# Second attention of a Flamingo-style block: scores issued in turn, VectorE's side work spread over three engines, and constant matmuls on TensorE

## The chip, the cores and the metric

The kernel runs on one NeuronCore of a Trainium2 chip. TensorE (PE) multiplies, VectorE (DVE), ScalarE (ACT) and GpSimd (POOL) do the elementwise work, and SyncE (SP) issues most transfers. The metric is the device time of one execution in microseconds (us), the median of several.

## The reference, cut to what matters

Four residual updates are made on `x` of shape (4, 256, 256). The change touches the end of the second one and all of the third, an attention over the context `ctx` of shape (4, 256, 64), with 32 query heads and 8 key/value heads of 8 channels:

```python
x = x + tanh(g_ffn[0])   * L0_ffn(layernorm(x))               # 4 of 32 experts for each token
x = x + tanh(g_xattn[1]) * L1_xattn(layernorm(x), ctx, ctx)
x = x + tanh(g_ffn[1])   * L1_ffn(layernorm(x))               # 32 experts and a shared one, dense

def L1_xattn(q, k, v):                 # B=4, S=256, KV=8, G=4, D=8
    scores  = einsum('bkgsd,bktd->bkgst', qh, kh) / sqrt(8)
    weights = softmax(scores, axis=-1)
    return einsum('bkgst,bktd->bkgsd', weights, vh)
```

## The kernel before, in words

The program has five stages: the first attention and the routing, the 63 expert blocks of the first feed-forward layer, the second attention, the routing of the last layer (it begins inside the attention), and the 34 dense blocks of the last layer. Only the attention, its prologue and the step into the dense blocks are touched.

Every engine runs its own instruction list in order and waits on semaphores. The order is written out by hand: the PE, DVE, ACT and POOL sections of the source each have a loop over the same 64 steps (`NSTEP`), 16 for each of 4 batches, and small tables (`STATS_AT`, `APPLY_AT`, `SPLIT_AT`, `QFLIP_AT`) say at which step side work stands.

A quad of four steps handles 8 of the 32 heads of a batch. Scores are computed twice. First come the scores with query tokens on the partitions (`s_mm`, L1089), and DVE takes their maximum over the keys (`unit_max`, L1578). PE transposes the maxima (`max_flip`), DVE writes them negated (`save_max`, L1586), and SP moves them by two small DMAs into a spare contraction row of `qS` (L347). Then come the scores with keys on the partitions (`st_mm`, L1115); the spare row subtracts the maximum. ACT takes the exponential of 128x1024 values (L692), and PE multiplies by the values (`av_mm`, L1135). A column of ones in `v1` gives the softmax sum. ACT copies the result out (`save_oq`), PE transposes it back (`o_flip`), and DVE divides, scales by tanh and adds it to `x` (`add_o`, L1593 to L1599).

The score matmuls contract over 32 rows only. Each uses one of the array's four groups of 32 rows, group `g`: in `st_mm` the groups are 0 and 1 for the first two steps of a quad and 2 and 3 for the last two; the two units of `s_mm` in a step use groups 0 and 1, then 2 and 3, in alternation.

Buffers in PSUM: banks 0 to 2 hold the `s_mm` scores (one unit of 128x512 in each), banks 4 and 5 hold the `st_mm` scores of one step, banks 6 and 7 the outputs, and bank 3 is the tray for all transposes. Since banks 4 and 5 are single, `st_mm` of a step waits for the exponential of the step before.

Side work on DVE: `combine(n)` adds the four routed expert rows of token tile n to `x` (four dependent operations, L1460); `ln_stats` and `ln_apply` are the layer norm, with its power on POOL (L375); `q_split` builds the split copies of the queries (L1569 to L1572) that `q_flip` transposes. Tiles 0 and 1 are combined ahead of the attention, the pairs 2 and 3, 4 and 5, and 6 and 7 in steps 0, 6 and 22.

Of the kernel before, what the change touches and what calls it, by code (L numbers as in the profile page):

```python
# [16 lines left out]
P = 128  # L17
# [37 lines left out]
def build(nc, x_d, ctx_d, ctxT_d, wkT_d, rows_d, router_d, ident_d, select_d, order_d, we_d, wc_d, w1_d, out_d, xs_d, ys_d,  # L55
          cw1_d):
    with ExitStack() as ctx:
# [54 lines left out]
        ones = sb("ones", [P, P], BF16)  # L112
        wkT = sb("wkT", [CD + 1, CD])
# [65 lines left out]
        with ExitStack() as scope:  # L179
# [3 lines left out]
            o_tok = scope.enter_context(nc.sbuf_tensor("o_tok", [P, 2, QH, HD], F32))  # L183
# [84 lines left out]
        STATS_AT, APPLY_AT = {0: 1}, {1: 1}  # L268
        SPLIT_AT = {1: 2, 3: 3}
        QFLIP_AT = {2: 4, 3: 5, 5: 6, 7: 7}  # L270
        for nb in range(2, NB):
            at = (nb - 2) * STEPS
            STATS_AT[at + 6], APPLY_AT[at + 8] = nb, nb
            SPLIT_AT[at + 13], SPLIT_AT[at + 17] = 2 * nb, 2 * nb + 1
            for k in range(4):
                QFLIP_AT[at + (15, 17, 19, 21)[k]] = 4 * nb + k

        QBANK = (4, 3, 4, 3)
# [8 lines left out]
        def _(sp):  # L287
# [30 lines left out]
            for n in range(4):  # L318
                load_y(n)
# [22 lines left out]
            for mq in range(4 * NB):  # L342
# [6 lines left out]
                if mq in (2, 3):  # L349
                    load_y(2 * mq)  # L350
                    load_y(2 * mq + 1)
# [15 lines left out]
        def _(pool):  # L367
# [58 lines left out]
            for b in range(NBLK):  # L426
                if b + XRING < NBLK:
                    fetch(b + XRING)
                if b >= 2:
# [7 lines left out]
                               ALU.add).then_inc(v_set, 1)  # L437
            ln_rstd(6, (0, 1))
            ln_rstd(7, (2, 3))
            for step in range(NSTEP):  # L440
                b, k = step // STEPS, step % STEPS
                if step in STATS_AT and step:
                    ln_rstd(6 + STATS_AT[step], (2 * STATS_AT[step], 2 * STATS_AT[step] + 1))
                if b == NB - 1 and k in (D_STATS, D_STATS + 1):
# [12 lines left out]

            w_low(0, 0)
# [14 lines left out]
        def _(sc):  # L473
# [179 lines left out]
            def q_save(u):  # L653

                n, jh = u // 2, u % 2
                sc.wait_ge(qT_ready, u + 1)
                src = bank[QBANK[u] if u < 4 else 3]
# [3 lines left out]
            def save_oq(qi):  # L661
# [4 lines left out]
                sc.activation(oq[:, qi % 2], bank[6 + qi % 2], ACT.Copy).then_inc(oq_saved, 1)  # L666
# [17 lines left out]

            for u in range(4):
                q_save(u)
            for step in range(NSTEP):
# [8 lines left out]
                if step % 4 == 1 and step > 4:  # L696
                    save_oq(step // 4 - 1)
# [27 lines left out]
        def _(pe):  # L725
# [85 lines left out]
            def x_flip(h):  # L811

                if h == 0:
                    pe.wait_ge(max_done, 32 * NB)
# [37 lines left out]
            def dispatch():  # L852

                pe.wait_ge(order_set, 3)
# [204 lines left out]
            def bank3_free():  # L1059

                pe.wait_ge(qT_saved, flips["q"])
# [673 lines left out]
```

## Time and profile before

| | us |
|---|---|
| three runs, median (lowest to highest) | 687.9 (686.64 to 689.93) |
| the profiled execution | 684.79 |
| its span | 683.0 |
| PE busy | 609.6 (89%) |
| DVE busy | 433.1 (63%) |
| ACT busy | 217.0 (32%) |
| POOL busy | 217.9 (32%) |

The page cuts the span into 40 slices of 17 us; each digit is a share in tenths:

```profile
PE   7678699999999999177798898887899999999996
DVE  5875632222222222378768778964788888888887
ACT  2562133333333333123446357653411111111110
POOL 1216756666666664300000000002222222222220
PEclk9855589999999999755658569976999999999999
```

The PEclk row is the granted TensorE clock: 9 is close to 2.4 GHz and 5 is 1.2 GHz. The slice with a PE digit of 1 is the gap between the expert blocks and the attention. The attention fills the slices after it, up to about 462 us, and the dense blocks the rest. TensorE is busy nearly everywhere by this measure, but a busy matmul at the low clock takes longer, so the busy share alone does not say how near to its best it is.

### The profile page before, as it was taken

How to read it: one execution, taken by the hardware profiler on the slowest of the kernel's cores; microseconds unless marked ns; L12 is line 12 of the kernel's file. 1: busy time of each engine (PE TensorE's matmuls, PEld its weight loads, DVE VectorE, ACT ScalarE, POOL GpSimd, SP SyncE). 2: the span in 40 equal slices, each digit the busy share in tenths (PEclk: the TensorE clock that was granted, in tenths of full speed). 3: DMA queues.
4: the chain of work that ended last, by engine and by line, in shares of the span. 5: the costliest groups of instructions: out<-in, count | busy, mean ns of one | idle time of the engine just before them, and what ended most of it. 6: DMA issues, size and time to landing. Idle time of an engine off the chain costs nothing.

```text
span 683.0 us, 11580 instructions
## 1 busy us (share of the span) xinstructions
PE 609.6 (89%) x3741; PEld 466.9 (68%) x3741; DVE 433.1 (63%) x1078; ACT 217.0 (32%) x427; POOL 217.9 (32%) x225
## 2 busy tenths in 40 slices
PE   7678699999999999177798898887899999999996
PEld 3477588888888888153344454444589999888896
DVE  5875632222222222378768778964788888888887
ACT  2562133333333333123446357653411111111110
POOL 1216756666666664300000000002222222222220
PEclk9855589999999999755658569976999999999999
DMA  9937022222223332310210000000143444433442
GB/s 331 432 168 247 21 80 87 92 86 87 91 85 88 91 85 64 121 57 1 64 62 2 2 1 3 3 1 15 57 145 132 141 136 133 138 135 134 137 135 77
DMA packets 25893, 67.80 MB, mean 99 GB/s; under 512 B 4763, under 2 KB 12475, under 8 KB 25084
## 3 DMA queue, kind: packets, MB, share of 16 engines
q1 hardware_dynamic: 17996, 49.75, 20.5%
q0 software_dynamic: 6048, 16.52, 8.5%
q10 hardware_dynamic: 1808, 0.98, 0.6%
q8 instruction: 25, 0.41, 0.2%
q14 instruction: 16, 0.13, 0.1%
HBM read 56.63 MB, written 10.49 MB: 98 GB/s over the span
## 4 chain that ended last, share of the span: by engine, by line
PE 77%; DVE 12%; ACT 5%; DMA 2%; issue 2%; POOL 1%; SPq 0%; DVEq 0%; ACTq 0%
PE psum L963 14%; PE psum L991 13%; PE psum L729 11%; PE psum L911 8%; PE psum L904 8%; PE psum L1135 4%; PE psum L1115 4%; PE psum L930 4%; PE psum L932 4%; ACT ex L692 3%; DVE row_max L1578 3%; DVE x L1460 2%; PE psum L1089 2%; PE psum L875 2%; DMA router<-in_router 1%
## 5 line engine op out<-in xcount | busy, mean ns | idle before, releaser
L380 POOL TENSOR_TENSOR w_lo<-w_raw,w_hi 128x512 fp32r<-128x512 f32 x34 | 53.2, 1565 | 149.8 <-ACT w_hi L527 149.8
L1578 DVE TENSOR_REDUCE row_max<-psum 128x2 f32<-128x512 f32 x128 | 81.4, 684 | 21.8 <-PE psum L1089 21.7
L692 ACT ACTIVATE ex<-psum 128x1024 f32<-128x1024 f32 x64 | 65.5, 1024 | 65.6 <-PE psum L1115 64.5
L409 POOL DMA_INDIRECT ys_scratch<-yb,to_row x63 | 62.2, 987 | 55.1 <-ACT yb L640 53.2
L1449 DVE COPY actT<-psum 128x256 f32<-128x256 f32 x63 | 26.7, 424 | 80.3 <-PE psum L729 80.3
L527 ACT ACTIVATE w_hi<-w_raw 128x512 fp32r<-128x512 f32 x34 | 21.5, 632 | 154.5 <-PE psum L991 154.5
L375 POOL TENSOR_TENSOR rstd<-var,half_pow 128x2 f32<-128x2 f32 (+1 forms) x14 | 10.4, 742 | 188.4 <-DVE var L1223 188.4
L403 POOL DMA_INDIRECT xg<-xs_scratch,from_row x63 | 61.6, 978 | 21.8 <-issue 18.0
L911 PE MATMUL psum<-w_c,xTb 128*128 x252 | 65.7, 384 | 0.0
L904 PE MATMUL psum<-w_e,xTb 128*128 x252 | 58.1, 354 | 0.9 <-ACT xTb L625 0.6
L1089 PE MATMUL psum<-kS,qS 32*128 32x256 f32 x256 | 45.5, 388 | 14.8 <-DVE row_max L1578 14.7
L1530 DVE SCALAR_TENSOR_TENSOR product<-psum,cwB 128x512 f32<-128x512 f32 x64 | 44.3, 692 | 17.5 <-PE psum L963 13.2
L1135 PE MATMUL psum<-ex,v 128*32 128x256 f32 x512 | 54.1, 505 | 0.1
L633 ACT ACTIVATE gated<-psum 128x224 f32<-128x224 f32 x63 | 22.5, 358 | 92.0 <-PE psum L911 91.9
L1439 DVE TENSOR_TENSOR act<-gated,psum 128x96 f32<-128x96 f32 x63 | 16.0, 254 | 53.6 <-ACT gated L633 53.6
L963 PE MATMUL psum<-xT_hi,w_hi 128*128 128x512 f32 x136 | 47.0, 427 | 0.8 <-POOL w_lo L380 0.8
L904 PEld LDWEIGHTS psum<-w_e,xTb 128*128 128x128 f32 x252 | 40.3, 193 | 10.6 <-issue 8.0
L991 PEld LDWEIGHTS psum<-w_hi,act_hi 128*128 128x128 f32 x272 | 41.3, 189 | 7.8 <-issue 1.5
L1115 PE MATMUL psum<-qS,kS 32*128 32x256 f32 x256 | 40.6, 402 | 6.7 <-ACT ex L692 6.1
L1115 PEld LDWEIGHTS psum<-qS,kS 32*128 32x128 f32 x256 | 25.0, 239 | 31.1 <-issue 16.6
L729 PE MATMUL psum<-ident,k_tok 128*128 128x128 f32 x128 | 29.6, 396 | 18.4 <-DVE k_tok L1572 15.0
L911 PEld LDWEIGHTS psum<-w_c,xTb 128*128 128x128 f32 x252 | 43.5, 193 | 3.4
(208 smaller groups left out, 1206.0 us busy)
## 6 DMA issues: line engine op xcount, KB each, us to landing
cwB<-cw_scratch SPq DMA_DIRECT2D x31, 512.0 KB, 3.8
w_e<-in_we SPq DMA_DIRECT2D x4, 2560.0 KB, 20.9
w_raw<-in_w SPq DMA_DIRECT2D x34, 256.0 KB, 3.7
w_c<-in_wc SPq DMA_DIRECT2D x2, 3072.0 KB, 24.3
yk<-ys_scratch SPq DMA_DIRECT2D x8, 512.0 KB, 4.0
xs_scratch<-xn SPq DMA_DIRECT2D x1, 1024.0 KB, 13.5
out_x<-x SPq DMA_DIRECT2D x4, 256.0 KB, 2.4
xg<-xs_scratch,from_row POOLq DMA_INDIRECT x63, 3.4
```

Of the source, the lines that this page charges most:

```text
L403: pool.indirect_dma_start(xg[:, b % XRING], None, xs_d, bass.IndirectOffsetOnAxis(from_row[:, b:b + 1].bitcast(U32), 0)).then_inc(xg_in[b ...
L409: pool.indirect_dma_start(ys_d, bass.IndirectOffsetOnAxis(to_row[:, b:b + 1], 0), yb[:, b % YRING], None).then_inc(y_out[b % YRING], 16)
L692: sc.activation(ex[:, step % 3], psum[:, 4:6, :].rearrange("p g (j s) -> p (g j) s", j=2), ACT.Exp, scale=SCORE_SCALE).then_inc(exp_done, 1)
L729: ins = pe.transpose(out, src, ident[0:n, 0:n])
L904: pe.matmul(to, xTb[:, b % 2, k], w_e[:, bass.ds(e0 + 2 * INTER0 * k, 2 * INTER0)], start=(k == 0), stop=(k == KC - 1), skip_group_check=True)
L911: last = pe.matmul(to, xTb[:, b % 2, k], w_c[:, bass.ds(c0 + 2 * P * k, 2 * P)], start=(k == 0), stop=(k == KC - 1), skip_group_check=True)
L963: last = pe.matmul(bank[h], wp[:, slot, D + k * P:D + (k + 1) * P], xp[:, k, h * HALF:(h + 1) * HALF], start=(m == 0), stop=(m == 5))
L991: last = pe.matmul(bank[4 + n // 2][:, (n % 2) * D:(n % 2 + 1) * D], ap[:, h, tt * P:(tt + 1) * P], wp[:, slot, 0:D], start=first and n % ...
L1089: last = pe.matmul(bank[gs % 3][:, jj * S:(jj + 1) * S], qS[32 * g:32 * g + 32, j, (2 * b + st) * P:(2 * b + st + 1) * P], kS[32 * g:32 * ...
L1115: last = pe.matmul(bank[4 + gi][:, jj * S:(jj + 1) * S], kS[32 * g:32 * g + 32, j, b * S + tc * P:b * S + (tc + 1) * P], qS[32 * g:32 * g ...
L1135: last = pe.matmul(bank[6 + qi % 2][at:at + QW, gp * S:(gp + 1) * S], v1[:, 2 * b + tc, 2 * q + jj], ex[:, step % 3, 2 * gi + jj, :], star ...
L1578: ve.tensor_reduce(row_max[:, 2 * b + st, 2 * jp:2 * jp + 2, g], bank[gs % 3].rearrange("p (j t) -> p j t", j=2), AX.X, ALU.max).then_inc( ...
```

## The change

Six things change, all in the attention.

1. `scores` issues the eight score matmuls of a step in turn, one of `st_mm`, one of `s_mm`. The unit of `s_mm` becomes a pair of 128x1024 in two banks (0 and 1, or 2 and 3), and DVE takes its maximum with one instruction instead of two. The row groups of both kinds alternate with the step, in opposite phase, so the eight matmuls of a step use all four groups.
2. `combine` of tiles 4 to 7 and `q_split` of tiles 2 to 7 move from DVE to POOL. `combine` there is four multiplications and four additions. Tiles 2 and 3 are combined on DVE ahead of the first maxima.
3. `save_max` moves from DVE to ACT, one step later in the quad.
4. The factor tanh is multiplied into `v1` once (POOL), and the addition of the attention's output to `x` moves from DVE to POOL.
5. The tray for transposes moves to bank 7, the outputs use bank 6 alone, and `q_flip` goes by halves of a tile pair, spread over more steps.
6. `keep_warm` issues matmuls of constants (ones by zeros, 128x512, bf16): 16 and 12 ahead of the attention, and 1, 1 and 2 in steps 1, 2 and 3 of each quad. They add zero to bank 6.

```diff
-        STATS_AT, APPLY_AT = {0: 1}, {1: 1}
+        STATS_AT, APPLY_AT, COMBINE_AT, SPLIT_AT = {}, {}, {7: 5}, {}
...
+            if nb > 2:
+                COMBINE_AT[at + 3], COMBINE_AT[at + 7] = 2 * nb, 2 * nb + 1
+            STATS_AT[at + 13], APPLY_AT[at + 14] = nb, nb
...
+            def combine(n):
+                pool.wait_ge(yk_in[n % 2], 16 * (n // 2 + 1))
+                pool.wait_ge(x_done[1], n)
+                for k in range(TOP0):
+                    y = yk[:, n % 2, k]
+                    pool.tensor_tensor(y, y, weight_of[:, n, k:k + 1].broadcast_to([P, D]), ALU.mult).then_inc(pool_chain, 1)
...
+                    ins = pool.tensor_tensor(x[:, n], yk[:, n % 2, k], x[:, n], ALU.add)
...
+            def s_wait(pr):
+                b, jp, st = pr // 16, pr // 4 % 4, pr // 2 % 2
+                pe.wait_ge(qT_saved, 4 * b + 2 * (jp // 2) + st + 1)
+                if pr >= 2:
+                    pe.wait_ge(max_done, pr - 1)
...
+            def scores(step, pr):
+                st_wait(step)
+                if pr < NSTEP:
+                    s_wait(pr)
+                for m in range(4):
+                    st_one(step, m)
+                    if pr < NSTEP:
+                        s_one(pr, m)
...
-                if step % 4 == 0 and qi >= 2:
-                    pe.wait_ge(oq_saved, qi - 1)
+                if step % 4 == 0 and qi:
+                    pe.wait_ge(oq_saved, qi)
...
+            def keep_warm(count, into, first):
+                for _ in range(count):
+                    pe.matmul(bank[into], ones[:], zeros[:, 0:1].unsqueeze(1).broadcast_to([P, 4, P]), start=first, stop=first,
+                              skip_group_check=True)
+            pe.wait_ge(y_saved, NBLK)
+            pe.wait_ge(yk_in[0], 16)
+            keep_warm(16, 6, True)
+            pe.wait_ge(x_done[1], 1)
+            keep_warm(12, 6, True)
...
+            for pr in range(4):
+                s_mm(pr)
             max_flip(0)
-            for gs in range(8, 15):
-                s_mm(gs)
-            st_mm(0)
+            for pr in range(4, 7):
+                s_mm(pr)
             for step in range(NSTEP):
                 b, k = step // STEPS, step % STEPS
+                scores(step, step + 7)
                 if step >= 1:
                     av_mm(step - 1)
+                    if step % 4:
+                        keep_warm((0, 1, 1, 2)[step % 4], 6, False)
```

On TensorE, a step in the middle of the attention stood like this before (L1115 are the scores under the keys, L1089 the scores for the maxima, L1135 the product with the values, L729 the transposes):

```order
L1115 MATMUL psum<-qS,kS 128x256 [waits exp_done]
L1115 MATMUL psum<-qS,kS 128x256 x3
L1089 MATMUL psum<-kS,qS 128x256 [waits max_done,qT_saved]
L1089 MATMUL psum<-kS,qS 128x256
L1089 MATMUL psum<-kS,qS 128x256 [waits max_done,qT_saved]
L1089 MATMUL psum<-kS,qS 128x256
L1135 MATMUL psum<-ex,v1 32x256 [waits exp_done]
L1135 MATMUL psum<-ex,v1 32x256 x3
L729 MATMUL psum<-ident,oq 128x2x64 [waits mT_saved,ot_read,qT_saved,oq_saved]
L729 MATMUL psum<-ident,oq 128x2x64 x3
```

The same step (the third of a quad) stands like this now (L1194, L1157, L1226, L791 in that order of meaning, and L1246 the constants):

```order
L1194 MATMUL psum<-qS,kS 128x256 [waits max_done,qT_saved,exp_done]
L1157 MATMUL psum<-kS,qS 128x256
L1194 MATMUL psum<-qS,kS 128x256
L1157 MATMUL psum<-kS,qS 128x256
L1194 MATMUL psum<-qS,kS 128x256
L1157 MATMUL psum<-kS,qS 128x256
L1194 MATMUL psum<-qS,kS 128x256
L1157 MATMUL psum<-kS,qS 128x256
L1226 MATMUL psum<-ex,v1 32x256 [waits exp_done]
L1226 MATMUL psum<-ex,v1 32x256 x3
L1246 MATMUL psum<-zeros,ones 128x512
L791 MATMUL psum<-ident,oq 128x2x64 [waits mT_saved,ot_read,qT_saved,oq_saved]
```

The two kinds of scores now alternate, the first carries the waits of both, and a constant matmul stands between the product and the transposes.

On VectorE, the stretch around steps 6 to 8 stood like this before (L1578 maximum, L1586 negated maxima, L1593 to L1599 output, L1460 `combine`, L1215 to L1223 layer-norm statistics):

```order
L1578 TENSOR_REDUCE row_max<-psum 128x2 [waits s_ready] x4
L1593 RECIPROCAL o_rec<-psum 128x16 [waits ot_ready]
L1595 TENSOR_TENSOR o_tok<-psum,o_rec 128x128 [waits chain]
L1599 SCALAR_TENSOR_TENSOR x<-o_tok,tanh_g,x 128x2x64 [waits ot_read]
L1460 SCALAR_TENSOR_TENSOR x<-yk,weight_of,x 128x256 [waits yk_in0]
L1460 SCALAR_TENSOR_TENSOR x<-yk,weight_of,x 128x256 [waits chain] x3
L1460 SCALAR_TENSOR_TENSOR x<-yk,weight_of,x 128x256 [waits yk_in1]
L1460 SCALAR_TENSOR_TENSOR x<-yk,weight_of,x 128x256 [waits chain] x3
L1215 BN_STATS bn<-x 128x6 [waits x_done_B]
L1215 BN_STATS bn<-x 128x6
```

The same steps are now only these (L1676 maximum of a pair, L1684 and L1688 the output):

```order
L1676 TENSOR_REDUCE row_max<-psum 128x2x2 [waits s_ready] x8
L1684 RECIPROCAL o_rec<-psum 128x16 [waits ot_ready]
L1688 TENSOR_TENSOR o_tok<-psum,o_rec 128x128 [waits chain]
L1676 TENSOR_REDUCE row_max<-psum 128x2x2 [waits s_ready] x4
L1684 RECIPROCAL o_rec<-psum 128x16 [waits ot_ready]
```

The eight `combine` operations are gone from between two maxima; POOL has them, 16 for the same two tiles. The statistics of the pair stand at step 13.

## Rows read from the trace of the kernel before

**Rows 1.** The page: the chain that ended last, by engine.
```profile
PE 77%; DVE 12%; ACT 5%; DMA 2%; issue 2%; POOL 1%; SPq 0%; DVEq 0%; ACTq 0%
```

**Rows 2.** By stretch: length; busy (count) PE, PEld, DVE, ACT, POOL; clock; DMA; GB/s.
```profile
339.20:362.10 22.90, 22.72 (x164) 11.31 (x164) 16.02 (x33) 11.10 (x13) 0.00 (x0) 0.50 0.14 48
...
381.00:403.00 22.00, 21.82 (x154) 10.74 (x155) 15.26 (x32) 10.79 (x12) 0.00 (x0) 0.50 0.01 2
403.00:439.00 36.00, 32.08 (x368) 17.48 (x366) 32.05 (x67) 24.89 (x29) 0.14 (x1) 0.99 0.01 3
```

**Rows 3.** ScalarE's exponentials in time: start, duration, [idle before and releaser].
```profile
306.26 1.02 ACT L692 ACTIVATE ex<-psum 128x1024 f32<-128x1024 f32 x1 [9.89 <-PE psum L1115]
...
331.55 1.02 ACT L692 ACTIVATE ex<-psum 128x1024 f32<-128x1024 f32 x1
...
339.19 1.02 ACT L692 ACTIVATE ex<-psum 128x1024 f32<-128x1024 f32 x1 [6.62 <-PE psum L1115]
...
362.76 1.03 ACT L692 ACTIVATE ex<-psum 128x1024 f32<-128x1024 f32 x1
...
404.67 1.03 ACT L692 ACTIVATE ex<-psum 128x1024 f32<-128x1024 f32 x1
406.29 1.02 ACT L692 ACTIVATE ex<-psum 128x1024 f32<-128x1024 f32 x1 [0.59 <-PE psum L1115]
...
439.06 1.02 ACT L692 ACTIVATE ex<-psum 128x1024 f32<-128x1024 f32 x1
...
461.99 1.02 ACT L692 ACTIVATE ex<-psum 128x1024 f32<-128x1024 f32 x1 [1.75 <-PE psum L1115]
```

**Rows 4.** VectorE in time, around the second stall.
```profile
330.12 4.00 DVE L1460 SCALAR_TENSOR_TENSOR x<-yk,weight_of,x 128x256 f32<-128x256 f32 x8
...
335.30 2.48 DVE L1578 TENSOR_REDUCE row_max<-psum 128x2 f32<-128x512 f32 x4
```

**Rows 5.** TensorE in time at the low clock, two steps of a quad.
```profile
343.25 0.79 PE L1115 MATMUL psum<-qS,kS 32*128 32x256 f32 x4
...
344.40 1.08 PE L1135 MATMUL psum<-ex,v 128*32 128x256 f32 x8
...
348.10 0.58 PE L1115 MATMUL psum<-qS,kS 32*128 32x256 f32 x2
348.11 0.58 PE L1089 MATMUL psum<-kS,qS 32*128 32x256 f32 x2
...
348.84 1.08 PE L1135 MATMUL psum<-ex,v 128*32 128x256 f32 x8
```

**Rows 6.** TensorE in time at the full clock, the third step of a quad.
```profile
418.78 0.64 PE L1135 MATMUL psum<-ex,v 128*32 128x256 f32 x8
419.34 0.42 PEld L729 LDWEIGHTS psum<-ident,oq 128*128 128x128 f32 x4 [0.41 <-issue]
...
419.93 0.38 PE L1115 MATMUL psum<-qS,kS 32*128 32x256 f32 x2
```

**Rows 7.** TensorE in time at the program's start: constant matmuls 128x512.
```profile
1.06 4.70 PE L745 MATMUL psum<-ones 128*128 128x512 bf16 x14 [1.06 <-DVE ones L1207]
```

**Rows 8.** All engines in time, between the expert blocks and the first step.
```profile
284.12 4.00 DVE L1460 SCALAR_TENSOR_TENSOR x<-yk,weight_of,x 128x256 f32<-128x256 f32 x8 [7.72 <-DMA yk<-ys_scratch]
...
291.90 3.83 PE L729 MATMUL psum<-ident,k_tok 128*128 128x128 f32 x16 [14.77 <-DVE k_tok L1572]
...
302.49 7.74 SPq L347 DMA_DIRECT2D qS<-neg_mT  x4
...
305.41 0.58 PE L1115 MATMUL psum<-qS,kS 32*128 32x256 f32 x2
```

**Rows 9.** GpSimd's groups by shape: count, busy us, mean ns.
```profile
L436 POOL TENSOR_TENSOR v<-ctx_hi,ctx_lo 128x512 f32<-128x512 f32 x1 | 1.3, 1267 | 0.0
```

**Rows 10.** All engines in time, from the attention into the dense blocks.
```profile
465.41 1.26 POOL L380 TENSOR_TENSOR w_lo<-w_raw,w_hi 128x512 fp32r<-128x512 f32 x1 [14.38 <-ACT w_hi L527]
...
466.64 0.35 DVE L1599 SCALAR_TENSOR_TENSOR x<-o_tok,tanh_g,x 128x128 f32<-128x128 f32 x1
```

More of the change, by code:

```diff
@@ L317, in _ @@
                 sp.wait_ge(y_out[i], 16 * ((NBLK - i + YRING - 1) // YRING))
-            for n in range(4):
+            for n in range(6):
                 load_y(n)
@@ L437, in _ @@
                                ALU.add).then_inc(v_set, 1)
+            adds = [0]
+            def combine(n):
[4 more added lines that the diff above has]
+                    pool.tensor_tensor(y, y, weight_of[:, n, k:k + 1].broadcast_to([P, D]), ALU.mult).then_inc(pool_chain, 1)
+                adds[0] += TOP0
+                for k in range(TOP0):
+                    pool.wait_ge(pool_chain, 1 + adds[0])
+                    ins = pool.tensor_tensor(x[:, n], yk[:, n % 2, k], x[:, n], ALU.add)
+                    if k == TOP0 - 1:
+                        ins.then_inc(x_done[1], 1)
+                    else:
+                        ins.then_inc(pool_chain, 1)
+                        adds[0] += 1
@@ L695, in _ @@
                     q_save(QFLIP_AT[step])
-                if step % 4 == 1 and step > 4:
+                if step % 4 == 1 and step // 4 + 1 < 4 * NB:
+                    save_max(step // 4 + 1)
+                if step % 4 == 0 and step:
                     save_oq(step // 4 - 1)
@@ new lines, in s_wait, with s_one @@
+            def s_wait(pr):
[3 more added lines that the diff above has]
+                    pe.wait_ge(max_done, pr - 1)
+            def s_one(pr, m):
+                b, jp, st, gp = pr // 16, pr // 4 % 4, pr // 2 % 2, pr % 2
+                jj, gi = m // 2, m % 2
+                g, j = 2 * gp + gi, 2 * jp + jj
+                last = pe.matmul(bank[2 * (pr % 2) + gi][:, jj * S:(jj + 1) * S],
+                                 qS[32 * g:32 * g + 32, j, (2 * b + st) * P:(2 * b + st + 1) * P],
+                                 kS[32 * g:32 * g + 32, j, b * S:(b + 1) * S], start=True, stop=True)
+                if m == 3:
+                    last.then_inc(s_ready, 1)
@@ L1134, in av_mm @@
                         at = QW * (2 * jj + gi)
[L1135 removed]
+                        last = pe.matmul(bank[6][at:at + QW, gp * S:(gp + 1) * S],
                                          v1[:, 2 * b + tc, 2 * q + jj], ex[:, step % 3, 2 * gi + jj, :],
@@ L1604, in _ @@
             q_split(1)
-            for gs in range(8):
-                unit_max(gs)
-            save_max(0)
-            for gs in range(8, 16):
-                unit_max(gs)
+            combine(2)
+            combine(3)
+            for pr in range(4):
+                unit_max(pr)
+            ve.wait_ge(x_done[1], 4)
+            ln_stats(pair_of(1))
+            for pr in range(4, 6):
+                unit_max(pr)
+            ln_apply(7, pair_of(1))
+            unit_max(6)
             for st in range(NSTEP):
                 b, k = st // STEPS, st % STEPS
-                ahead = 8 * (st // 4 + 2) + 2 * (st % 4)
-                if ahead < 32 * NB:
-                    unit_max(ahead)
-                    unit_max(ahead + 1)
-                if st % 4 == 0 and st // 4 + 1 < 4 * NB:
-                    save_max(st // 4 + 1)
+                if st + 7 < NSTEP:
+                    unit_max(st + 7)
                 if st % 4 == 2 and st > 4:
```

188 lines of the change are left out of this document (99 added, 89 removed).

## The prediction, as it was made before the changed kernel had run

> **What bounds the kernel now.** I read the chain of waits first: PE holds 77% of it [rows 1]. That alone would suggest that adding matmuls costs time and that moving work off DVE is worth little. The table by stretch says otherwise. PE reads as busy for 22.72 of 22.90 us and for 21.82 of 22.00 us in two stretches in which the granted clock is 0.50, that is 1.2 GHz, and it retires 164 and 154 instructions in them. From 403 to 439 us the clock is 0.99 (2.4 GHz), and there it retires 368 in 36.00 us, 10.2 a microsecond against 7.1 [rows 2]. So within the attention two things bound the time: the clock, and whatever stopped PE before it fell.
>
> The exponentials are the best ruler, since there is one for each of the 64 steps. Step 0 is at 306.26, step 63 at 461.99: 155.7 us [rows 3]. The pieces (step numbers by counting the rows between):
> - At the high clock, step 34 at 404.67 to step 54 at 439.06: 34.39 us for 20 steps, 1.72 each [rows 3].
> - At the low clock, step 9 at 339.19 to step 18 at 362.76: 23.57 us for 9 steps, 2.62 each [rows 3]. The stretch after the third stall has the same length for as many steps [rows 2].
> - A stall between steps 8 and 9: 339.19 - 331.55 = 7.64 us [rows 3]. DVE spends 4.00 us of it in eight `combine` operations, then statistics, and only at 335.30 four maxima that had waited, 2.48 us [rows 4]. There are three such stalls, one for each pair of tiles combined inside the loop.
>
> After the second and third of these stalls the clock is low for some 22 us, although PE is busy throughout [rows 2]. A stall therefore costs about 7.6 - 1.7 = 5.9 us by itself and 9 x (2.62 - 1.72) = 8.1 us afterwards.
>
> At the high clock two loops are close together. ACT's next exponential starts 406.29 - 404.67 = 1.62 us after the last, with 0.59 idle for PE in it [rows 3]: 1.02 for the exponential and 0.59 for the scores of the next step through the single pair of banks. DVE is busy 32.05 of 36.00 us [rows 2], with two maxima of about 0.62 each in every step [rows 4].
>
> **The change, part by part.**
>
> *The stalls.* After the change DVE does inside the loop only one maximum instruction a step, the two output operations a quad, and for pairs 2 and 3 statistics and application, at steps 13, 14, 29 and 30. I price a 128x1024 maximum at 1.24 us, twice 0.62 [rows 4]; ACT's 1.02 for as many elements [rows 3] is the lower bound. DVE's load in a quad is then 4 x 1.24 + 0.6 = 5.6 us against some 6.9 for the quad below, so the 2 us of layer-norm work fit into the slack of about two quads with the lookahead of one pair. The three stalls go: 7.64 becomes one step, 3 x 5.9 = 17.7 us.
>
> *The same work on POOL.* `combine` there is eight operations of 128x256. The row of POOL's addition of 128x512 is 1.27 us [rows 9], so 0.65 each and 5.2 us a tile; twice that (10.4) is my upper bound for the broadcast operand and for contention. POOL has nothing else: combine(4) starts after the queries of tiles 2 and 3 are split, at about 310 us; combine(5) stands behind the first addition of the output (step 6) and is needed at step 13, seven steps or 12 us later. At 5.2 us both are hidden, at 10.4 just so; combine(6) and (7) at steps 19 and 23 are needed at step 29. SP's queue has load_y(6) and load_y(7) behind the fifth maximum row, which wait for combine(4) and (5); both are done by then, so the maxima behind them aren't held. I take 0, with 0 to +4 as bounds. DVE's own operations might be slowed by POOL's traffic. The maxima read PSUM. The Trainium skill (GPSIMD Engine Reference, Specifications) says that POOL shares its SBUF interfaces with VectorE, with contention against DVE instructions that have two SBUF inputs, and that it is about half as fast on two-input work. By that rule POOL would take the upper bound, and the sum would not move.
>
> *PE's steps at the high clock.* In the third step of a quad the product starts at 418.78, the weight load of the next transposes at 419.34 and the next scores at 419.93 [rows 6]: 0.56 and 0.59. The scores before it take about 0.45 when both kinds overlap (0.74 at the low clock: 348.10 to 348.84) and 0.67 when they don't (1.15: 343.25 to 344.40) [rows 5]; the two values at the high clock are my scaling of these by 0.6. The overlap is there already in the steps in which the two kinds use different row groups, although all `st_mm` of a step stand ahead of its `s_mm`: the row of L1089 starts 0.01 after the first of L1115 [rows 5]. The change extends it to the other half of the steps. A constant matmul costs 512 columns: 14 took 4.70 us at the start, where the clock was low for most of it [rows 7], 0.34 each; at 2.4 GHz I take 0.21 and 0.1 for the change between array shapes. A quad of PE:
>  - step 0: 0.45 + 0.57 = 1.02, below the loop of 1.62.
>  - step 1: 0.45 + 0.57 + 0.3 + 0.35 for the maxima's transposes, and 0.05 for bank 6 (the product now waits for the copy of the quad before): 1.72.
>  - step 2: 0.45 + 0.57 + 0.2 + 0.6 = 1.83.
>  - step 3: 0.45 + 0.57 + 0.5 = 1.52, below 1.62.
> That is 1.62 + 1.72 + 1.83 + 1.62 = 6.8 us, and 0.2 for query transposes, which stand in three of six cases where there is no slack: 7.0 a quad, 1.75 a step. This is 0.03 slower than the 1.72 of before: at the high clock the constants eat what the overlap gives. The Trainium skill (TensorEngine Tiling, Key Properties) says that changing the tiling mode drains the engine, which speaks against constants between the products and the next scores. Rows 6 show the size of it, 0.59 for four transposes; a drain twice what I allow would make it 1.85 a step, and the sum 5 us worse.
>
> *The row of maxima.* `save_max` on ACT comes a step later in the quad. From SP's issue at 302.49 to the scores that need it, 305.41, are 2.92 us [rows 8], an upper bound, as maxima held those scores too. The new schedule leaves three steps less about 2.1 us, 3.1 us. I take 0; at worst 0.5 a quad, 8 us.
>
> *The clock.* Here is the choice of the whole forecast. Before the steps the constants run: from the landing of the first tile at 284.12 [rows 8] 16 of them take, by rows 7, about 5 us, 12 more at the high clock 2.6, so they end near 291.9, when the first query transposes can start anyway [rows 8]. Cost 0, up to +2 if the clock rises late. Then the prologue's maxima leave PE mostly idle for 10 us, and I expect the clock to be low again at step 0. Within the loop each quad has four matmuls of full height and 512 columns more, and the scores are packed tighter. The clock rose by itself before at 362 and 403 us, both times two to four steps after query transposes had come in (steps 15, 17 and 31, 33 of `QFLIP_AT`), which are also full-height work added to the same steps; it then held to 444 us at 1.72 a step, with nothing but the quad's own work for most of it. So I take four steps low, and the high clock from there to step 54.
>
> *The prologue.* DVE ends the query splits near 292.7, then combines tiles 2 and 3 (4.0 [rows 4]) to 296.7; six maxima at 1.24 and statistics of 1.3 put the sixth at 305.4, which `scores(0)` waits for, as its first matmul carries both waits. Before, step 0's scores started at 305.41 [rows 8]. No gain. Step 1 waits for application and the seventh maximum, 2.0 us.
>
> *The end.* POOL now adds the last output before w_lo. Before, w_lo ran at 465.41, ahead of DVE's addition at 466.64 [rows 10]; now it stands behind an addition that starts at about that time. The first dense matmuls are 1 us later: +1. The last ten steps with their routing work I leave as they are (461.99 - 439.06 = 22.9 us [rows 3]); the clock is at 1.2 GHz in parts of them, so up to 5 us could be had.
>
> **The sum.** Step 63 at 306.3 + 2.0 + 4 x 2.67 + 49 x 1.75 + 22.9 = 427.6, where 2.67 is a cold step with its share of constants: 0.74 + 1.02 + 4 x 0.5 / 4 for constants and 0.4 for transposes. Against 461.99 that is 34.4 less, and with +1 at the end 33.4. The profiled execution took 684.79, so 651.4; the median of the runs is 3.1 above it, and I predict 654 for the median.
>
> **Rivals.**
> 1. *The clock falls again.* Side work at steps 13 and 29 or the wait of `scores` for both semaphores stops PE briefly, and some 16 more steps run low: 16 x 0.92 = 15 us, 669. For it: it fell three times before. Against it: no DVE block of 4 us is left. 0.20.
> 2. *It stays low* (the other side). The constants cost 0.5 us a step at 1.2 GHz and the clock does not rise in the loop: steps 1 to 54 at 2.67 are 142 us, step 63 at 306.3 + 2.0 + 141.5 + 22.9 = 472.7, 10.7 later than before, +1: about 700. It decides when more than 40 of the 53 steps are low. For it: 9 low steps in a row before, with PE fully busy. Against it: each of those stretches ended when a little full-height work came in. 0.05.
> 3. *Better.* The clock is high from step 0 and holds in the last ten steps: 4 x 0.92 = 4 and up to 5 us more: 645. 0.15.
> 4. *The change does less than it says*: POOL's `combine` is late or the maxima's row is late at each quad, 4 to 8 us: 660. 0.10.
> The forecast itself has 0.50, and its own range is 648 to 659.
>
> **Numbers.** 0.5% of 688 is 3.4 us, about what a measurement of this kernel can tell from no change. Faster 0.93, same 0.02, slower 0.05. The range is 642 to 671; it leaves out the second rival and the tails of the others.
>
> **What would show it.** Right: the exponentials 1.7 to 1.8 apart from about step 5 to step 54, no gap over 3 us among them; granted clock near 1 there; `combine` of tiles 4 to 7 as POOL rows of about 0.65; maxima of about 1.2. Wrong: low clock over many quads (rivals 1 and 2), exponentials that wait for the `qS` row or for DVE, a maximum row much above 1.24, or first scores later than 306.

## The result, and the profile after

The changed kernel took 665.4 us (median of 4 runs, 663.92 to 666.93); the kernel before, run beside it and in the three runs shown above, 688.91 (686.64 to 690.77). The ratio is 0.966, with a 95% interval of 0.962 to 0.970: 23.5 us faster. 654 had been predicted, with a range of 642 to 671. The direction and the range held; the gain was overestimated by nearly half, 34 us against 23.5. Executions of one kernel fall into a faster and a slower state; the ratios here and below compare the faster one, the medians take all runs.

| | before | after |
|---|---|---|
| the profiled execution | 684.79 | 663.92 |
| its span | 683.0 | 661.9 |
| PE / DVE / ACT / POOL busy | 609.6 / 433.1 / 217.0 / 217.9 | 592.3 / 406.0 / 222.5 / 256.7 |

The page of after in 40 slices, now of 16.5 us each:

```profile
PE   7967869999999999955888889778899999999996
DVE  4695452323232323349576867765688888888887
ACT  2373323333333333312576767555211111110110
POOL 1122956666666667332446300112222222222221
PEclk8655779999999999966799999898899999999999
```

In the row of the granted clock the attention now has nines where it had fives and sixes; DVE has one 8 left in the loop where it had three 8s and a 9, and POOL has gained some work. The change answers to the groups of before like this. First the chain [rows 1]:

```profile
PE 79%; DVE 9%; ACT 3%; issue 3%; DMA 3%; POOL 2%; SPq 0%; DVEq 0%; ACTq 0%; POOLq 0%
```

PE still leads it, and again that tells little. The stretches tell more. The columns are those of [rows 2]; the first stretch is steps 0 to 5, the second steps 5 to 56, the third the tail:

```profile
310.90:323.00 12.10, 10.53 (x82) 4.02 (x82) 7.02 (x7) 6.39 (x8) 7.44 (x13) 0.57 0.01 2
323.00:421.20 98.20, 84.46 (x994) 39.73 (x998) 72.79 (x102) 69.04 (x89) 30.27 (x53) 1.00 0.05 13
421.20:440.20 19.00, 15.43 (x122) 7.52 (x119) 12.24 (x50) 10.37 (x15) 1.29 (x3) 0.82 0.01 1
```

For 98.2 us the clock is at 1.00, that is 2.4 GHz throughout. Before, the two low stretches of [rows 2] alone were 45 us. PE is busy for 84 of the 98 us, so something else costs time there.

The exponentials on ScalarE, the ruler of [rows 3], in a quad with query transposes:

```profile
385.37 1.03 ACT L752 ACTIVATE ex<-psum 128x1024 f32<-128x1024 f32 x1
...
387.28 1.02 ACT L752 ACTIVATE ex<-psum 128x1024 f32<-128x1024 f32 x1
...
390.42 1.02 ACT L752 ACTIVATE ex<-psum 128x1024 f32<-128x1024 f32 x1 [1.21 <-PE psum L1194]
392.09 1.02 ACT L752 ACTIVATE ex<-psum 128x1024 f32<-128x1024 f32 x1 [0.65 <-PE psum L1194]
393.72 1.02 ACT L752 ACTIVATE ex<-psum 128x1024 f32<-128x1024 f32 x1
...
396.74 1.02 ACT L752 ACTIVATE ex<-psum 128x1024 f32<-128x1024 f32 x1
```

Two of these intervals are 1.67 and 1.63 us; two others are 3.14 and 3.02. No gap of 7 us is left, but gaps of 3 us came in their place, each where a query transpose stands in a step that also transposes something else (the second or third of a quad).

To compare traces I cut each at the same events: the first and the last of the expert blocks' matmuls of `w_e` with the tokens (`psum<-w_e,xTb`), exponentials 0, 5, 56 and 63, and the first matmul of the dense blocks. "Low" is the time between exponentials 0 and 63 at 1.2 GHz. The profiled executions, in us:

| kernel | first expert matmul | last expert matmul to step 0 | 0 to 5 | 5 to 56 | 56 to 63 | 0 to 63 | low | 63 to dense |
|---|---|---|---|---|---|---|---|---|
| before | 84.7 | 33.6 | 18.6 | 118.5 | 18.6 | 155.7 | 88 | 4.8 |
| after | 89.8 | 33.7 | 12.2 | 98.1 | 19.0 | 129.3 | 17 | 5.6 |

The loop gave 26.4 us, the step into the dense blocks cost 0.8, and 4.6 us were lost ahead of anything that the change touches in the attention (the last expert matmul is at 272.6 before and 277.2 after). The expert blocks themselves take 188.0 and 187.4 us, the dense stage 216.1 and 216.2. These are one execution of each kernel. A second one of the kernel before (e4 below) had a loop of 147.2 us, with 24 us less at the low clock, and against that one the loop gave 17.9 us.

### The profile page after: what moved, and what is told of

Read it like the earlier page. It is cut to its first block, busy times and chain, and to the rows that moved or that the text cites. A ratio compares the mean times of both kernels' runs of the same rounds, so it can differ in the third digit from the quotient of the medians.

```text
span 661.9 us, 11677 instructions
## 1 busy us (share of the span) xinstructions
PE 592.3 (89%) x3833; PEld 447.8 (68%) x3833; DVE 406.0 (61%) x949; ACT 222.5 (34%) x443; POOL 256.7 (39%) x292
## 4 chain that ended last, share of the span: by engine, by line
PE 79%; DVE 9%; ACT 3%; issue 3%; DMA 3%; POOL 2%; SPq 0%; DVEq 0%; ACTq 0%; POOLq 0%
PE psum L1025 15%; PE psum L1053 14%; PE psum L791 9%; PE psum L973 8%; PE psum L966 8%; PE psum L1226 5%; PE psum L992 4%; PE psum L994 4%; PE psum L1194 4%; PE psum L1246 3%; ACT ex L752 1%; DVE row_max L1676 1%; PE psum L937 1%; POOL cell L419 1%; DVE x L1558 1%
## 5 line engine op out<-in xcount | busy, mean ns | idle before, releaser
L1676 DVE TENSOR_REDUCE row_max<-psum 128x4 f32<-128x1024 f32 x64 | 77.7, 1223 | 25.2 <-PE psum L1157 24.8
L685 ACT ACTIVATE gated<-psum 128x224 f32<-128x224 f32 x63 | 22.5, 357 | 91.6 <-PE psum L973 91.6
L1226 PE MATMUL psum<-ex,v 128*32 128x256 f32 x512 | 43.1, 409 | 5.4 <-ACT oq L718 4.8
L966 PEld LDWEIGHTS psum<-w_e,xTb 128*128 128x128 f32 x252 | 39.8, 191 | 10.4 <-issue 7.4
L1635 DVE TENSOR_TENSOR act_lo<-product,act_hi 128x512 fp32r<-128x512 f32 x64 | 44.3, 692 | 2.2
L1630 DVE SCALAR_TENSOR_TENSOR product<-psum,product 128x512 f32<-128x512 f32 x64 | 44.3, 692 | 2.2
L1053 PE MATMUL psum<-w_hi,act_hi 128*128 128x256 f32 x272 | 43.6, 283 | 0.6 <-DVE act_hi L1633 0.6
L1053 PE MATMUL psum<-w_lo,act_hi 128*128 128x256 f32 x272 | 43.6, 283 | 0.0
L1053 PE MATMUL psum<-w_hi,act_lo 128*128 128x256 f32 x272 | 43.6, 283 | 0.0
```

The lines of the kernel that those rows point to most:

```text
L966: pe.matmul(to, xTb[:, b % 2, k], w_e[:, bass.ds(e0 + 2 * INTER0 * k, 2 * INTER0)], start=(k == 0), stop=(k == KC - 1), skip_group_check=True)
L1053: last = pe.matmul(bank[4 + n // 2][:, (n % 2) * D:(n % 2 + 1) * D], ap[:, h, tt * P:(tt + 1) * P], wp[:, slot, 0:D], start=first and n % ...
L1226: last = pe.matmul(bank[6][at:at + QW, gp * S:(gp + 1) * S], v1[:, 2 * b + tc, 2 * q + jj], ex[:, step % 3, 2 * gi + jj, :], start=(gp == ...
L1676: ve.tensor_reduce(row_max[:, 2 * b + st, 2 * jp:2 * jp + 2, 2 * gp:2 * gp + 2].rearrange("p j g -> p g j"), psum[:, 2 * (pr % 2):2 * (pr ...
```

## The experiments

The ratio of each is against the kernel before. Its own runs scatter by several us in these sessions (672.92 to 692.87), so where a few us matter the table of stretches decides, from one profiled execution of each kernel. Steps 5 to 56 repeat within 0.1 us where the clock is high throughout and the work is the same (98.1 or 98.2 in after, e3, e6 and e8), but differ by 5 us where it is not (118.5 and 113.2 in before and e4). That table for all kernels, with the median and the ratio:

| kernel | median | ratio (95%) | first expert matmul | 0 to 5 | 5 to 56 | 56 to 63 | low | 63 to dense |
|---|---|---|---|---|---|---|---|---|
| e1, transposes apart | 653.5 | 0.957 (0.943 to 0.971) | 89.5 | 12.1 | 90.1 | 17.8 | 14 | 5.6 |
| e2, no constants in the loop | 662.1 | 0.973 (0.958 to 0.988) | 91.9 | 9.9 | 94.2 | 19.8 | 18 | 6.5 |
| e3, no constants ahead | 663.0 | 0.973 (0.962 to 0.983) | 88.9 | 10.5 | 98.2 | 17.8 | 10 | 5.6 |
| e4, before, again | 681.9 | one run | 86.5 | 18.6 | 113.2 | 15.4 | 64 | 4.4 |
| e5, no constants | 663.2 | 0.973 (0.959 to 0.986) | 90.5 | 11.1 | 98.0 | 19.2 | 33 | 6.5 |
| e6, not in turn | 663.1 | 0.970 (0.958 to 0.981) | 88.7 | 10.5 | 98.1 | 17.8 | 9 | 5.6 |
| e7, same row groups | 676.9, 684.7, 737.6, 740.1 (each run) | none | 87.8 | 14.5 | 120.7 | 16.9 | 52 | 5.6 |
| e8, combination on DVE, one by one | 661.4 | 0.970 (0.959 to 0.981) | 88.8 | 10.8 | 98.1 | 17.7 | 11 | 5.6 |
| e9, before without combination | 671.2 | 0.981 (0.975 to 0.986) | 84.8 | 14.9 | 99.9 | 16.1 | 42 | 4.8 |
| e10, before with constants | 679.7 | 0.995 (0.986 to 1.004) | 87.4 | 18.7 | 111.0 | 15.1 | 38 | 4.4 |
| e11, combination on DVE, in pairs | 669.7 | 0.978 (0.973 to 0.984) | 84.7 | 10.1 | 109.9 | 17.8 | 29 | 5.6 |
| e12, the best found | 648.9 | 0.947 (0.939 to 0.956) | 84.6 | 10.1 | 84.9 | 15.2 | 5 | 7.6 |

**The query transposes apart (e1).**

```diff
-        QFLIP_AT = {4: 4, 6: 5, 9: 6, 12: 7}
+        QFLIP_AT = {3: 4, 7: 5, 11: 6, 15: 7}
...
-                QFLIP_AT[at + (20, 22, 25, 28)[k]] = 4 * nb + k
+                QFLIP_AT[at + (19, 23, 27, 31)[k]] = 4 * nb + k
```

> The changed kernel with the query transposes at steps 3, 7, 11, 15 and 19, 23, 27, 31 and so on, the fourth of a quad, where neither the maxima nor the output are transposed. Theory A (the missing 8 us inside the loop are query transposes that share the single tray with another transpose and wait for ScalarE's copy): the intervals of 3.0 and 3.1 us between exponentials go, each fourth step costs about 0.4 more, and the time falls by 6 to 8 us against the changed kernel, to 657 to 660. Theory B (constants and changes of array shape are the cost of the steps): the transposes cost the same anywhere, within 1.5 us of the changed kernel's 665.

Steps 5 to 56 took 90.1 instead of 98.1 us. That is Theory A. The intervals of 3.1 and 3.0 us are gone, and each transpose costs the step in which it stands 0.36 us (2.03 instead of 1.67). The exponentials of e1 around one of them, with ScalarE's copies:

```profile
367.19 1.02 ACT L752 ACTIVATE ex<-psum 128x1024 f32<-128x1024 f32 x1
368.95 1.03 ACT L752 ACTIVATE ex<-psum 128x1024 f32<-128x1024 f32 x1 [0.74 <-PE psum L1194]
370.49 0.60 ACT L710 ACTIVATE qS<-psum 128x512 fp32r<-128x512 f32 x1 [0.51 <-PE psum L791]
370.99 1.02 ACT L752 ACTIVATE ex<-psum 128x1024 f32<-128x1024 f32 x1
```

And in the changed kernel, TensorE and ScalarE at the step before 390.42:

```profile
387.97 0.60 PE L791 MATMUL psum<-ident,k_tok 128*128 128x128 f32 x4
388.61 0.60 ACT L710 ACTIVATE qS<-psum 128x512 fp32r<-128x512 f32 x1 [0.30 <-PE psum L791]
389.31 0.63 PE L791 MATMUL psum<-ident,oq 128*128 128x128 f32 x4 [0.73 <-issue]
390.31 0.64 PE L1226 MATMUL psum<-ex,v 128*32 128x256 f32 x8
```

The query transposes fill the tray from 387.97. The output's transposes stand right behind them on PE's list and use the same bank, so they wait for ScalarE's copy and start only at 389.31; the next scores stand behind these. The row puts the 0.73 us of idle time down to issue, but the end of the copy at 389.21 is what it follows, and moving the transposes took the gap away.

**The constants (e2, e3, e5).** In e2 the two lines of the loop go, in e3 the 28 ahead of it, in e5 both:

```diff
-                    if step % 4:
-                        keep_warm((0, 1, 1, 2)[step % 4], 6, False)
```

> The changed kernel without the constant matmuls inside the loop; the 28 ahead of it stay. If they are what keeps the clock high: low stretches return after step 8, steps of about 2.3 to 2.6 in them, 675 or more. If the gap-free steps alone keep it high (as from 403 to 444 us in the kernel before), the clock is the same and each quad loses 0.2 to 0.3 us of TensorE's work: 660 to 664.

The second branch held: the clock rose at 319.8 us (321.1 with them) and stayed, and steps 5 to 56 took 94.2 instead of 98.1 us. The constants in the loop cost 3.9 us in this stretch. The stretch of e2:

```profile
322.90:417.10 94.20, 73.07 (x942) 35.66 (x946) 71.58 (x102) 69.01 (x89) 30.14 (x53) 1.00 0.05 14
```

The clock is the same 1.00 with PE busy for 73 us and not 84. In the tail, where PE waits for routing work, e2 is low for longer (19.8 and 6.5 against 19.0 and 5.6), which gives back 1.7 us.

> The changed kernel without the 28 constant matmuls ahead of the attention; those in the loop stay. If they are worth something it is through the 16 query transposes and the first score matmuls, which then run at 1.2 GHz: but step 0 waits for VectorE's sixth maximum, whose first input then comes some 2 us later. My theory: 1 to 2 us slower, 666 to 668. The rival, that VectorE hides it all: within 0.5 us of 665.

The rival held: step 0 came 33.4 us after the last expert matmul, as with them (33.7). Steps 0 to 5 were even shorter, 10.5 against 12.2, since the clock rose at 316.7; it did so in e6 and e8 too, which keep these constants.

> The changed kernel with no constant matmul at all. If the two sets of constants act alone, this is the sum of both single removals. If either one is enough to bring the clock up, it is slower than that sum: low steps of 2.3 to 2.6 over 20 to 30 us at the start of the loop, 8 to 12 us more than the changed kernel.

With neither, the clock is low until 335.4 us, step 9, and the loop takes 128.3 us, as the changed kernel's 129.3. I had expected it 8 to 12 us slower; the low steps came, but what they cost is what the missing constants save. Whether the constants ahead of the loop made the clock of e2 rise earlier (319.8) than that of e5, or chance did, one profile of each can't tell. A stretch of e5 at the low clock, and the whole:

```profile
322.80:420.80 98.00, 77.81 (x942) 37.53 (x946) 71.88 (x102) 69.11 (x89) 30.11 (x53) 0.93 0.04 13
322.80:335.00 12.20, 10.94 (x83) 4.78 (x84) 6.29 (x7) 6.70 (x9) 4.79 (x8) 0.50 0.00 1
```

**The order of the eight matmuls, and their row groups (e6, e7).** e6 puts the four under the keys first:

```diff
                 for m in range(4):
                     st_one(step, m)
+                for m in range(4):
                     if pr < NSTEP:
                         s_one(pr, m)
```

> The changed kernel with the four matmuls under the keys first and the four for the maxima behind them, row groups as in the change. If TensorE overlaps them whenever the row groups differ, whatever the order (what the trace of before showed), the time is the same within 1 us and the exponential may even start 0.05 us earlier in each step. If strict order counts, the eight take 0.65 instead of 0.45 in each step: 5 us slower in the steps where TensorE is the limit.

98.1 us for steps 5 to 56, to the tenth the same as in turn: the alternation in the program's order is worth nothing. e7 keeps the order in turn but lets both kinds use the same two groups:

```diff
-                b, jp, st, gp = pr // 16, pr // 4 % 4, pr // 2 % 2, pr % 2
+                b, jp, st, gp = pr // 16, pr // 4 % 4, pr // 2 % 2, (pr + 1) % 2
```

> The changed kernel with both kinds of scores of a step in the same two row groups, issued in turn. If different row groups are what lets them overlap, eight matmuls take 0.65 to 0.7 at the high clock instead of 0.45, the exponential waits 0.15 to 0.2 longer in every step, since its scores now alternate with others in the same groups: 10 us slower, about 675. If the groups don't matter: same.

The loop took 152.1 us in the profiled execution, 22.8 more than the changed kernel, against 10 expected. TensorE at the high clock in e7, one step:

```profile
372.10 0.39 PE L1194 MATMUL psum<-qS,kS 32*128 32x256 f32 x2
372.32 0.28 PE L1157 MATMUL psum<-kS,qS 32*128 32x256 f32 x2
372.44 0.29 PE L1194 MATMUL psum<-qS,kS 32*128 32x256 f32 x2
372.56 0.28 PE L1157 MATMUL psum<-kS,qS 32*128 32x256 f32 x2
372.77 0.64 PE L1226 MATMUL psum<-ex,v 128*32 128x256 f32 x8
```

and the same step in the changed kernel:

```profile
386.74 0.38 PE L1194 MATMUL psum<-qS,kS 32*128 32x256 f32 x1
386.74 0.38 PE L1157 MATMUL psum<-kS,qS 32*128 32x256 f32 x1
...
387.18 0.64 PE L1226 MATMUL psum<-ex,v 128*32 128x256 f32 x8
```

Eight matmuls take 0.67 us in e7 (372.10 to 372.77) and 0.44 in the change (386.74 to 387.18), and the steps 1.86 to 1.98 against 1.62 to 1.77. That is the 10 us of the expectation, made of 51 steps by 0.2. The rest is the clock, which stayed at 1.2 GHz until 358 us in spite of all constants:

```profile
323.80:358.00 34.20, 32.47 (x192) 16.19 (x192) 14.44 (x19) 14.22 (x18) 6.83 (x11) 0.50 0.02 4
360.00:444.40 84.40, 75.42 (x785) 40.47 (x787) 59.14 (x80) 54.09 (x69) 22.74 (x41) 1.00 0.02 6
```

Its four runs spread from 676.9 to 740.1 us; only the one of 684.7 has a profile, and that one is compared. The kernel before shared row groups in half of its steps, e7 does in all, so e7 prices the sharing and not what this change gained by ending it.

**Where the combination stands (e8, e9, e11).** e8 takes the combination of tiles 4 to 7 back to VectorE, one tile at a time:

```diff
+                if st == 0:
+                    combine(4)
+                if st in COMBINE_AT:
+                    combine(COMBINE_AT[st])
```

> The changed kernel with the combination of tiles 4 to 7 on VectorE again, one tile at a time, at steps 0, 7, 19 and 23. VectorE has 0.4 us of slack in a step of 1.69, and a tile takes 2.0. Theory A (a stall matters mostly through the clock, and the constants hold it): each tile delays by 2.0 less the lookahead, 1 us, 4 us in all, clock as before: about 669. Theory B (the move to GpSimd was the main gain): stalls of several us and low clock after them, over 680.

98.1 us again for steps 5 to 56. Not even the 1 us a tile of Theory A appeared, and Theory B fell: with the rest of the change in place, POOL's help with the combination is worth nothing as long as a block is 2 us long. e11 puts them back in pairs:

> The changed kernel with tiles 4 and 5, and 6 and 7, combined back to back on VectorE at steps 6 and 22, as before, 4.0 us each. If the size of the block is what makes a stall (one tile at a time cost nothing): two gaps, each 2.4 to 3.5 us longer than the changed kernel's interval there. Theory A, the row groups let the clock survive or come back at once: 5 to 8 us slower in the loop, low time after them under 7 us each. Theory B, a stall of this size always brings 20 us of low clock: 15 us slower or more.

109.9 us: 11.8 more, 5.9 for each pair. ScalarE's exponentials around the first pair:

```profile
323.00 1.02 ACT L749 ACTIVATE ex<-psum 128x1024 f32<-128x1024 f32 x1 [0.64 <-PE psum L1191]
...
327.58 1.02 ACT L749 ACTIVATE ex<-psum 128x1024 f32<-128x1024 f32 x1 [3.06 <-PE psum L1191]
...
332.04 1.02 ACT L749 ACTIVATE ex<-psum 128x1024 f32<-128x1024 f32 x1 [0.37 <-PE psum L1191]
335.18 1.02 ACT L749 ACTIVATE ex<-psum 128x1024 f32<-128x1024 f32 x1 [2.11 <-PE psum L1191]
```

The gap itself is 4.58 us, 3.0 more than that step takes in the changed kernel, and two more steps of 4.46 and 3.13 follow, 1.4 longer each than there (3.02 and 1.76), at a clock that is low from 324.9 to 335.2. Half of the 5.9 us is thus the gap, half the low clock. It is between the theories: 10 us of low clock after a stall, not 7, and not the 27 of the kernel before. e9 is the kernel before with the combination all but left out:

> The kernel before with the combination of tiles 2 to 7 left out but for two columns of one operation each (its output lacks the expert rows of these tiles): VectorE has no block of 4 us in the loop. If the stalls cost what the prediction said (3 stalls of 5.9 us and the low clock after them), the loop from step 0 to 63 falls from 155.7 to about 115 to 120 us. If the clock stays low by itself in these steps, whose two kinds of scores share row groups half of the time, the stalls of 7.6 us go but low stretches of 2.6 a step remain: 135 or more.

Its loop took 131.0 us, 24.7 less than before by the first profile and 16.2 less than by e4. The stalls of 7.5 us shrank to 3.4 to 4.2, the low time from 88 or 64 to 42 us. Neither number of the expectation was met: the loop is between them, since the clock was still low from the start to 325 us and once more for 14 us after the last short stall. Its steps 5 to 56, with a mean clock of 0.89, take little more than the changed kernel's 98.1:

```profile
321.40:421.30 99.90, 90.74 (x932) 48.68 (x936) 88.05 (x195) 63.43 (x74) 2.77 (x4) 0.89 0.08 24
```

**The constants in the kernel before (e10).**

```diff
                 if step >= 1:
                     av_mm(step - 1)
+                    for _ in range((0, 1, 1, 2)[step % 4]):
+                        pe.matmul(bank[6 + step // 4 % 2], ones[:], zeros[:, 0:1].unsqueeze(1).broadcast_to([P, 4, P]),
+                                  start=False, stop=False, skip_group_check=True)
```

> The kernel before with the constants of the loop added (1, 1 and 2 in the second to fourth step of a quad) and nothing else. If constants bring the clock back sooner after a stall: low time inside the loop falls from 64 to 88 us to under 45, and the loop gets 5 to 10 us shorter although each step does more. If they only cost TensorE's time: loop equal or longer, 156 to 165 us.

After the two later stalls the clock was low for 10.2 us each (336.1 to 346.3 and 373.6 to 383.8); before and in e4 it was 27, 27, 27 and 17 us. So constants do bring the clock back sooner in that kernel. The loop got 10.9 us shorter than the first profile of before but only 2.4 shorter than e4, and the ratio is 0.995 with 1 inside the interval: a gain is not shown.

**A second profile of before (e4).**

> The kernel before, unchanged, for a second profile. The profiled executions before and after differ by 4.6 us already at the last expert block (272.6 and 277.2 us), ahead of all that was changed but one small memset. If that is chance of where the clock rises in the first stage, this profile has its first expert block between 84.7 and 90 us and not always at 84.7; if the memset caused it, it is at 84.7 within 0.5 us.

It had its first expert matmul at 86.5, and the others with the front of the change at 84.6 to 91.9, two of them (e11, e12), memset and all, at 84.7 and 84.6. The memset is not the cause. The first 10 us of all traces agree to about 1 us, but the clock then is high from 14.2 to 27.8 us in the profile of before, from 14.0 to 17.4 in e4, and not again before 27.6 in that of after, under the same matmuls. The 4.6 us between the two profiles are such a difference between executions.

**The best version (e12).** The transposes as in e1, no constants in steps 8 to 55, and the routing's transposes and logits one step later:

```diff
-        D_STATS, D_APPLY, D_FLIP, D_LOGITS, D_STATS2, D_APPLY2, D_ROUTE = 4, 6, 8, 9, 9, 11, 10
+        D_STATS, D_APPLY, D_FLIP, D_LOGITS, D_STATS2, D_APPLY2, D_ROUTE = 4, 6, 9, 10, 9, 11, 11
...
-                    if step % 4:
+                    if step % 4 and (step < 8 or step >= 56):
```

> The changed kernel with the query transposes in the fourth step of a quad, no constants in steps 8 to 55, and the transposes and logits for the last layer's routing one step later (57 and 58). From the single runs: 8 us less for the transposes, 3.5 us less for the constants, 1 to 3 less for the step in which TensorE waits for VectorE's last maximum: 651 to 655 from 665, and below the kernel with the transposes apart alone. If the tail's stall only moves by a step: 1 to 3 us less of that.

648.9 us (644.9 to 656.78), ratio 0.947. It is 16.5 us below the changed kernel's median and lies under all the others', under that of e1 by 4.6, which the scatter of the two (644.9 to 656.8 and 647.7 to 655.7) does not settle; their loops, 110.2 and 120.0 us, differ clearly. Its stretch from 5 to 56:

```profile
315.90:400.80 84.90, 74.16 (x946) 35.90 (x950) 71.64 (x102) 68.44 (x88) 30.14 (x53) 1.00 0.05 15
```

13.2 us less than the change for steps 5 to 56. Its steps are 1.62 and 1.67 nearly everywhere, the loop between exponential and scores that [rows 3] showed, and a query transpose in the fourth step, 0.36 in e1, is now free in eight of ten cases and costs 0.4 in two; the constants are what it no longer stands beside. In the tail 3.8 us are saved and 2.0 given back on the way to the dense blocks, and the dense stage takes 219.4 us against 216.2. That its first expert matmul came 5.2 us earlier than the changed kernel's is chance between executions and no gain.

## Why the prediction was right, and where its size was off

By its own steps:

- *The stalls go and the clock stays high.* Right. Step 0 to 5 took 12.2 us against 12.7 in the sum (2.0 and 4 times 2.67), and from there the clock was high up to step 56. It was argued from full-height work, though, and that reason is not what the runs show. The clock holds as well without the loop's constants (e2) and, once it has risen, without any (e5). In the second profile of the kernel before (e4) it rose the second time at 393.0 us, before the query transposes of step 31 had come in, so what the prediction took for the cause in the first profile was not needed here. What the runs do show is that no block of 4 us may be left: with two of them back, the clock fell after each (e11), and without them the loop of the kernel before had 22 to 46 us less at the low clock (e9). The prediction priced one at 5.9 us for the stall and 8.1 for the clock; in the changed kernel it cost 5.9 in all. Why the clock came up as it did stays open: with both kinds of scores in the same row groups in every step it stayed low until 358 us in spite of the constants (e7), but it rose at 325 in e9, where they share groups in half of the steps and there are no constants, and at 335 in e5, where they never share and there are no constants either.
- *The steps at 1.75 us.* This is the term that failed. Steps 5 to 54 took 417.72 - 323.05 = 94.7 us against 85.8. Quads without query transposes took 6.75 us (1.69, 1.77, 1.67, 1.62), as the sum's 6.8. The query transposes were priced at 0.2 a quad, 0.8 for the four of a pair of tiles; they cost 4.2 (20.99 us for the ten intervals from step 20 to 30 where 16.81 would be normal): 1.4 each in the second and third step of a quad, 0.7 each in the first. I had counted PE's time for them and not the wait for ScalarE's copy of the tray, behind which the next transpose of the same step stands. The tray was in the text of the change, and its wait in the order rows shown with the change. e1 took 8.0 us of it back, and its loop of 120.0 us is close to the 121.3 of the sum.
- *The overlap.* I had it right that different row groups, not the order, make the scores overlap; 0.44 us was measured against 0.45 taken. That the constants would eat what the overlap gives was right as well: a quad without query transposes takes 6.75 to 6.86 us before, 6.57 in e2 and 6.75 in the change, and e2 is 3.9 us shorter over 51 steps.
- *Changes of array shape.* The Trainium skill (TensorEngine Tiling, Key Properties) says that a change of tiling mode drains the engine. The quad's 6.75 us leave no room for twice the 0.1 I allowed; by e2 a constant matmul with its change of shape costs the loop 0.08 us net (3.9 us for 51 of them), since most of it is hidden. The drain itself is not isolated.
- *POOL.* Four multiplications of 0.61 and four additions of 0.73 are 5.4 us a tile against 5.2, and not the 10.4 of the upper bound. Hidden, as predicted; but e8 shows that the move was not needed. The Trainium skill (GPSIMD Engine Reference, Specifications) names contention with VectorE's instructions in a 2-port mode or with two SBUF inputs. The trace of e8 agrees for two inputs: one multiply-add of `combine` took 0.66 us beside POOL's work, against a median of 0.485. `ln_apply`, which reads one tile and two columns of scalars, took 0.54 to 0.57 us four times beside POOL's addition of the output, and never more than 0.41 before; in which mode it ran no trace shows. The maxima, which read PSUM, took 1.22 (1.24 predicted).
- *The prologue and the row of maxima.* Step 0 came 33.7 us after the last expert matmul against 33.6 before; no gain had been predicted. The quads without query transposes show no wait for the `qS` row. The constants ahead of the loop, predicted at 0, cost and gave nothing (e3).
- *The tail and the end.* 54 to 63 took 22.5 us against 22.9, and the dense blocks came 0.8 us later against 1.

The loop thus gave 26.4 us against 34.4 predicted: 8.9 us missing in steps 5 to 54, 0.9 gained outside them. The other 4.6 us of the profiled executions stand in the first stage and are chance between executions; the medians, which are less open to it, differ by 23.5. Rival 1 had the time (669) but not the mechanism: the clock did not fall in the middle of the loop. Rival 2 did not come for this kernel; e7 came nearer to it, with the clock low up to step 14. Rival 4, one wait of some us in each quad, was nearest in kind, with another wait than the ones it named.

Left open: what part of the gain each single piece has. The stalls alone account for 16 to 25 us of the loop (e9, which side depends on which profile of before it is held against), and sharing the row groups in every step costs 23 once the stalls are gone (e7, one profile), 10 of them through the steps and the rest through the clock. What ending the half-shared steps of before was worth is not measured: at the high clock it is the 0.2 us a quad that the constants took back. The moves of `save_max` to ScalarE and of `q_split` and the output's addition to POOL were not tried alone; e8 and e11 keep them, so the slack that hides a block of 2 us may come from them.

## What to carry to other kernels

Price a transpose through a shared PSUM tray by its whole round, transposes, wait for the copying engine, copy, and not by TensorE's time: a second user of the tray in a step cost 1.4 us here, a query transpose that had the tray to itself 0.7 in the first step of a quad and 0.4 or nothing in the fourth. Small matmuls in different row groups are worth arranging, whatever the order in which they are issued, and a block of side work on the engine that feeds TensorE should be cut until it fits the lookahead: 2 us blocks cost nothing here, 4 us blocks 5.9 us each. Matmuls of constants that keep the clock up should be taken out again once the gaps are closed, and the time compared.

## What the runs showed of the hardware

- Matmuls in different row groups overlap independently of their order in the program: in turn and four after four both gave 98.1 us (e6). I expected that from the trace, but not that the two would agree to the tenth.
- The first stage of the same code ran 7 us apart between executions (first expert matmul at 84.6 to 91.9 us), with the granted clock high at different times under the same matmuls. A difference of 4 us between two profiled executions of this program says nothing by itself.
- The clock of TensorE held at 2.4 GHz with PE busy for 73 of 94 us (e2), while it stayed at 1.2 GHz with PE busy for 32.5 of 34.2 us (e7). PE's busy share in the profile is thus no guide to the clock. At the low clock e7 retired 5.6 matmuls a microsecond and at the high one 9.3 (785 in 84.4 us).
